# Order of VectorE work in the last attention head: thresholds and first ternary weight blocks ahead of the token sums, and the scale row made in two PSUM banks

## The diff under test

The four token sums are no longer made in one go. VectorE makes the first, then the thresholds, the two ternary blocks of step 0 (gate and up), then `dga`, the first weight sum, the token sums 2 and 3, and the row; token sum 4 follows the transposed output of the last head. On TensorE both row matmuls come at step 22, into banks 6 and 7. The products of step 0 wait for token sum 3 (product 7) and 4 (product 4) one by one, where the first product waited for all four.

```diff
--- before.py
+++ after.py
@@ -778,23 +778,21 @@
                 e.wait_ge(hm_v, n)
                 e.tensor_tensor(out=hmx[:], in0=gs[:, n % 2, :], in1=hmx[:], op=ALU.max).then_inc(hm_v, 1)
 
-        def own_sums():
-            e.wait_ge(xqf_in, 16)
-            e.wait_ge(kv_ev, LAST_FILL)
-            e.tensor_tensor(out=tsum[:, 0, :, :, :].rearrange("p t f c -> p t (f c)"),
-                            in0=own(1, 0).rearrange("p t f c -> p t (f c)"),
-                            in1=own(0, 0).rearrange("p t f c -> p t (f c)"), op=ALU.subtract).then_inc(ts_v, 1)
-            e.wait_ge(ts_v, 1)
-            e.tensor_tensor(out=tsum[:, 1, :, :, :].rearrange("p t f c -> p t (f c)"),
-                            in0=own(1, 1).rearrange("p t f c -> p t (f c)"),
-                            in1=tsum[:, 0, :, :, :].rearrange("p t f c -> p t (f c)"), op=ALU.subtract).then_inc(ts_v, 1)
-            e.tensor_tensor(out=own(1, 0).rearrange("p t f c -> p t (f c)"),
-                            in0=own(1, 1).rearrange("p t f c -> p t (f c)"),
-                            in1=own(1, 0).rearrange("p t f c -> p t (f c)"), op=ALU.subtract).then_inc(ts_v, 1)
-            e.wait_ge(ts_v, 2)
-            e.tensor_tensor(out=tsum[:, 2, :, :, :].rearrange("p t f c -> p t (f c)"),
-                            in0=own(0, 1).rearrange("p t f c -> p t (f c)"),
-                            in1=tsum[:, 1, :, :, :].rearrange("p t f c -> p t (f c)"), op=ALU.subtract).then_inc(ts_v, 1)
+        def token_sum(k):
+            if k == 1:
+                e.wait_ge(xqf_in, 16)
+                e.wait_ge(kv_ev, LAST_FILL)
+                out, in0, in1 = tsum[:, 0, :, :, :], own(1, 0), own(0, 0)
+            elif k == 2:
+                e.wait_ge(ts_v, 1)
+                out, in0, in1 = tsum[:, 1, :, :, :], own(1, 1), tsum[:, 0, :, :, :]
+            elif k == 3:
+                out, in0, in1 = own(1, 0), own(1, 1), own(1, 0)
+            else:
+                e.wait_ge(ts_v, 2)
+                out, in0, in1 = tsum[:, 2, :, :, :], own(0, 1), tsum[:, 1, :, :, :]
+            e.tensor_tensor(out=out.rearrange("p t f c -> p t (f c)"), in0=in0.rearrange("p t f c -> p t (f c)"),
+                            in1=in1.rearrange("p t f c -> p t (f c)"), op=ALU.subtract).then_inc(ts_v, 1)
 
         def weight_scales():
             e.wait_ge(p_f, NF)
@@ -806,7 +804,7 @@
             e.wait_ge(sc_t, 1)
             e.tensor_copy(out=auxs[0:1, 4:6], in_=banks[7][0:1, 0:2]).then_inc(sc_v, 1)
 
-        def weight_rows():
+        def weight_thresholds():
             e.wait_ge(sc_t, 2)
             e.tensor_scalar(out=auxs[:, 8:10], in0=banks[7][:, 0:2], scalar1=1.0 / NW, scalar2=EPS,
                             op0=ALU.mult, op1=ALU.max).then_inc(sc_v, 1)
@@ -823,12 +821,17 @@
                             ).then_inc(sc_v, 1)
             e.wait_ge(sc_v, 9)
             e.reciprocal(out=hlow[:], in_=hlow[:]).then_inc(sc_v, 1)
+
+        def scale_diagonal():
+            e.wait_ge(sc_v, 10)
             for t in range(8):
                 e.tensor_scalar(out=dga[:, t, :], in0=identf[:], scalar1=sgs[:, t:t + 1], scalar2=None,
                                 op0=ALU.mult).then_inc(sg_v, 1)
+
+        def scale_row():
             for half in range(2):
                 e.wait_ge(sg_mm, half + 1)
-                e.tensor_copy(out=sgrow[:, half * 512:(half + 1) * 512], in_=banks[7]).then_inc(sg_row, 1)
+                e.tensor_copy(out=sgrow[:, half * 512:(half + 1) * 512], in_=banks[6 + half]).then_inc(sg_row, 1)
 
         e.wait_ge(qp_ev, 2 * (QCD + FD))
         e.wait_ge(xqs_o[0], 64)
@@ -850,16 +853,21 @@
                     pk += 1
         assert pk == 2 * NV
         weight_scales()
-        own_sums()
-        weight_rows()
+        token_sum(1)
+        weight_thresholds()
         tern_first(0, 0)
         tern_first(0, 1)
+        scale_diagonal()
         s3_sum(0)
+        token_sum(2)
+        token_sum(3)
+        scale_row()
         s2_sum(0)
         s1_sum(0)
         s4_sum(0)
         normalise(HN - 1)
         item_evac(("o", HN - 1, 0), 3)
+        token_sum(4)
         tern_first(1, 0)
         tern_first(1, 1)
         for st in range(FH + 1):
@@ -1182,15 +1190,12 @@
                 e.wait_ge(sc_v, 3)
                 e.matmul(out=banks[7][:, 0:2], lhsT=onesf[0:1, :], rhs=auxs[0:1, 4:6], start=True, stop=True
                          ).then_inc(sc_t, 1)
-            elif t in (14, 18):
-                half = (t - 14) // 4
-                if half == 0:
-                    e.wait_ge(sg_v, 8)
-                else:
-                    e.wait_ge(sg_row, 1)
-                e.matmul(out=banks[7], lhsT=onesf[:],
-                         rhs=dga[:, 4 * half:4 * half + 4, :].rearrange("p t c -> p (t c)"),
-                         start=True, stop=True).then_inc(sg_mm, 1)
+            elif t == 22:
+                e.wait_ge(sg_v, 8)
+                for half in range(2):
+                    e.matmul(out=banks[6 + half], lhsT=onesf[:],
+                             rhs=dga[:, 4 * half:4 * half + 4, :].rearrange("p t c -> p (t c)"),
+                             start=True, stop=True).then_inc(sg_mm, 1)
 
         for n in range(3):
             score(n)
@@ -1227,6 +1232,8 @@
 
         def prod7(n):
             e.wait_ge(ws3_v, n + 1)
+            if n == 0:
+                e.wait_ge(ts_v, 3)
             if n >= 2:
                 e.wait_ge(c21_v, n - 1)
             product(4 + n % 2, ws[:, 2, :, :], own(1, 0), True, m7)
@@ -1249,6 +1256,8 @@
         def prod4(n):
             e.wait_ge(tu_v, n + 1)
             e.wait_ge(s7_s, n + 1)
+            if n == 0:
+                e.wait_ge(ts_v, 4)
             product(4 + n % 2, up_w(n, 1), tsum[:, 2, :, :, :], False, m4)
 
         def prod5(n):
@@ -1258,7 +1267,6 @@
 
         e.wait_ge(xqf_in, 16)
         e.wait_ge(kv_ev, NITEM - 1)
-        e.wait_ge(ts_v, 4)
         e.wait_ge(sg_row, 2)
         for n in range(FH):
             prod1(n)
```

## What the kernel has to compute

```python
x = L0_attn_x                                  # (2, 4096, 2048)
xn = _layernorm(x, axis=-1)
x = x + _L0_attn_ref(xn, ...) + _L0_ffn_ref(xn, w_gate, w_up, w_down)

# attention: 16 heads of 128, causal, latent K/V (512) and latent Q (1536)
q = x @ w_dq.T @ w_uq.T
kv = x @ w_dkv.T @ w_ukv.T
attn = softmax(q @ k^T * SCALE + causal mask); out = (attn @ v) @ w_out.T

# feed-forward, every weight ternary, every activation rounded to 8 bits
scale = clip(mean(abs(w)), EPS, None)
wq = clip(round(w / scale), -1, 1) * scale
s = 127 / clip(max(abs(x), axis=-1), EPS, None)
xq = clip(round(x * s), -128, 127) / s
y = bitlinear(silu(bitlinear(x, w_gate)) * bitlinear(x, w_up), w_down)
```

## Where the time went without the edit

| what | value |
|---|---|
| time, median of 3 runs | 2315.78 us (2256.21 to 2328.6) |
| profiled execution | 2257.33 us; span 2255.8 us on its slowest core |
| spans of the 8 cores | 2235.4 to 2255.8 us, mean granted clock 0.991 to 0.995 |
| busy over the span | TensorE 96%, VectorE 62%, ScalarE 59% |
| granted clock, 840-870 / 870-880 / 880-890 / 890-900 us | 1.00 / 0.78 / 0.88 / 1.00 |
| TensorE busy in 870-880 / 880-890 / 890-900 / 900-910 us | 5.03 / 9.88 / 9.61 / 10.00 us |
| weighted-value matmuls of steps 8 to 14 of the last head | start at 868.52, 869.09, 869.69, 870.26, 870.88, 871.45, 872.07 us |

### Profiler output for the unedited kernel

One profiled execution on the slowest core, in us unless ns is written; L12 is line 12 of the kernel. 1 busy time (PEld: TensorE's weight loads), 2 busy tenths in 40 slices (PEclk: granted clock), 3 DMA queues, 4 the chain that ended last, 5 costly groups with the idle time before them and its releaser, 6 DMA issues.

```text
span 2255.8 us, 41982 instructions; the slowest of 8 cores (2235.4 to 2255.8 us)
## 1 busy us (share of the span) xinstructions
PE 2157.9 (96%) x13596; PEld 1128.6 (50%) x13596; DVE 1406.8 (62%) x2001; ACT 1321.6 (59%) x1603; POOL 122.2 (5%) x230
## 2 busy tenths in 40 slices
PE   3999889999999998999999999999998999999998
PEld 2554434677777775444444444444443444444443
DVE  6873523788888886777777777777765543322221
ACT  3763311777888775777777777777623355332220
POOL 0000110000000000000000000000001000000000
PEclk9999999999999999999999999999999999999999
DMA  9986897898988856999999999999839977965551
GB/s 276 284 196 132 184 195 183 273 288 291 297 293 292 288 198 225 313 305 301 307 305 299 309 308 298 309 304 301 233 90 257 276 270 255 302 228 200 206 200 55
DMA packets 88142, 571.11 MB, mean 253 GB/s; under 512 B 10050, under 2 KB 10050, under 8 KB 25474
## 3 DMA queue, kind: packets, MB, share of 16 engines
q1 hardware_dynamic: 56482, 384.13, 51.9%
q0 software_dynamic: 31456, 184.30, 29.2%
HBM read 547.42 MB, written 48.23 MB: 264 GB/s over the span
## 4 chain that ended last, share of the span: by engine, by line
PE 81%; DMA 8%; DVE 5%; issue 2%; ACT 2%; DVEq 0%; SPq 0%; ACTq 0%; POOL 0%; POOLq 0%
PE pp L1218 34%; PE pp L1339 13%; PE pp L1085 6%; PE pp L1057 4%; PE pp L1170 4%; PE pp L1120 4%; PE pp L1116 4%; PE pp L1277 3%; PE pp L1145 3%; DMA aos<-aob 2%; DMA hpair<-hs 2%; PE pp L1143 2%; DMA xr<-xk 1%; DVE accTw L656 1%; PE pp L1348 1%
## 5 line engine op out<-in xcount | busy, mean ns | idle before, releaser
L497 ACT ACTIVATE ptile<-pp 128x512 bf16<-128x512 f32 (+3 forms) x576 | 305.8, 561 | 126.4 <-PE pp L1149 71.4
L1218 PE MATMUL pp<-xqfm,tw 128*128 128x512 f16 x1024 | 241.9, 379 | 0.2 <-issue 0.2
L1218 PE MATMUL pp<-tsum,ws 128*128 128x512 f16 x1024 | 241.9, 379 | 0.0
L1218 PE MATMUL pp<-xqfm,ws 128*128 128x512 f16 x1024 | 231.6, 379 | 0.0
L554 ACT ACTIVATE td2i<-dst,thr 128x2048 int16<-128x2048 f32 x48 | 96.1, 2002 | 210.0 <-PE pp L1339 158.9
L1170 PE MATMUL pp<-vg,ptile 128*128 128x129 bf16 x2112 | 214.2, 220 | 0.3 <-ACT ptile L497 0.2
L656 DVE TENSOR_REDUCE accTw<-svr 128x1 f32<-128x1024 f32 x160 | 193.6, 1210 | 0.0
L1170 PEld LDWEIGHTS pp<-vg,ptile 128*128 128x128 bf16 x2112 | 153.4, 98 | 63.6 <-issue 7.2
L916 DVE TENSOR_SCALAR td<-td2i 128x2048 bf16<-128x2048 int16 x48 | 33.3, 693 | 216.4 <-ACT td2i L554 216.3
L1339 PE MATMUL pp<-hqa,td 128*128 128x512 bf16 x748 | 163.4, 379 | 1.7 <-DVE hst L989 1.7
L537 ACT ACTIVATE twi<-gst,thr 128x2048 int16<-128x2048 f32 x62 | 124.1, 2002 | 69.3 <-PE pp L1218 69.3
(11 more groups left out here) (190 smaller groups left out, 3435.0 us busy)
## 6 DMA issues: line engine op xcount, KB each, us to landing
gst<-wgt SPq DMA_DIRECT2D x64, 1024.0 KB, 9.2
ust<-wut SPq DMA_DIRECT2D x64, 1024.0 KB, 10.4
dst<-wdt SPq DMA_DIRECT2D x64, 1024.0 KB, 5.7
sgb<-wdt POOLq DMA_DIRECT2D x58, 1024.0 KB, 8.1
svr<-wgt SPq DMA_DIRECT2D x52, 1024.0 KB, 8.6
ssr<-wut POOLq DMA_DIRECT2D x36, 1024.0 KB, 9.8
xr<-xk SPq DMA_DIRECT2D x32, 1024.0 KB, 7.8
hs<-hst POOLq DMA_DIRECT2D x30, 1024.0 KB, 9.1
```

The source lines that it names most:

```text
L497: e.activation(out=ptile[:, n % 4, q0:512], in_=banks[3 + n % 3][:, q0:512], func=AF.Exp, scale=SCALE, bias=EXPB).then_inc(ex_s, 1)
L1218: mm = e.matmul(out=banks[bank_no], lhsT=weights[:, fc, :], rhs=tokens[:, :, fc, :], start=(start and fc == 0), stop=(fc == 7), skip_group ...
```

## Measured

New time over old: 0.9969, so close to no change.

| | before | after |
|---|---|---|
| time, median of 11 runs | 2257.51 us | 2249.09 us |
| ratio after / before, 95% interval | | 0.9969 [0.9957, 0.9981] |
| span of the profiled execution (slowest core) | 2255.8 us (core 4) | 2247.8 us (core 7) |
| TensorE from the weighted-value matmul of step 14 to the first product, 8 cores | 19.00 to 21.09 us, mean 20.18 | 13.62 to 13.65 us, mean 13.64 |
| longest idle time of TensorE in that stretch, 8 cores | 3.90 to 4.97 us | 0.18 to 0.24 us |

The change makes the kernel 0.31% faster, about 7 us by the ratio.

A forecast was written before the change was run, and what follows sets the result against it. TensorE was taken to set the end: 22 steps of 0.59 us and two row matmuls of about 0.9 us make 14.8 us for 20.9 us, saving about 6 us, so 2256 to 2257 us becomes 2250.5 us, range 2243 to 2316.

The forecast's parts named there:

- The wait disappears and the clock stays up: TensorE, last head: no wait for dga (done near 876 us) at step 22 (876.8 us), and the clock does not fall.
- The saving is about 6 us: TensorE from step 14 of the last head to the first product: 14.8 us instead of 20.9 us.
- The forecast stretch: TensorE from step 14 to the first product without the hole: 14.8 us.
- the 22 steps: TensorE's steps between step 14 and the first product, besides the row matmuls, forecast at 0.59 us each.
- Nothing else comes onto the path: VectorE's remaining work still fits: weight sums end near 884 us, token sum 4 near 893 us, just ahead of product 4.
- The way to a slower kernel: Step 0 weights land 13.4 us after issue, delaying dga; TensorE stops at step 22, clock drops: about 2260 us.
- The range: Whole kernel time 2243 to 2316 us around 2250.5 us, reaching up because the three times before spread to 2328.6 us.

## Looking back

### Why the prediction was right

The main cause: before the change TensorE stood idle in the last attention head for 3.90 to 4.97 us, waiting for a diagonal tile that VectorE made behind four token sums, and on all eight cores its granted clock fell to 0.50 in that idle time or just behind it; after it there is no such wait, and the path from step 14 of that head to the first feed-forward product is 13.64 us on average over the cores instead of 20.18 us. Of these 6.5 us the idle time itself is 4.5 us (the mean of the eight cores); the other 2 us fit the low clock: on the slowest core the first row matmul and the four steps behind it took 5.2 us, where one of the two row matmuls after the change (0.89 us) and four steps of 0.59 us make 3.2 us. TensorE sets the time from there on, so the gain comes out at the end: ratio 0.9969 [0.9957, 0.9981], about 7 us.

- *The wait disappears and the clock stays up.* Right. The diagonal was forecast for 876 us, 0.8 us ahead of the row matmuls; it was ready at 875.55 us, 2.44 us ahead of them (877.99 us). The margin came out larger mainly because the ternary blocks ahead of the diagonal did not wait for their weights: from the start of the first token sum to the diagonal VectorE took 9.3 us, where the forecast had 10.6 us. The granted clock was 0.78 and 0.88 in the two 10 us stretches before and 1.00 in both after.
- *The saving is about 6 us.* Right, somewhat small. The forecast stretch was 14.8 us (22 steps of 0.59 us and two row matmuls of 0.9 us); measured were 13.65 us on the slowest core. The term that was mis-sized is the 22 steps: they took 0.54 us on average. Three steps behind the row matmuls ran at 0.44 us, because TensorE makes the row for 1.8 us while ScalarE works off the exponentials of the steps ahead; that pays back 0.45 us of the row matmuls' time. And the last four steps, which have no scores left to make, took 1.63 us instead of 2.36 us; they took 1.65 us before the change too. On the side of before the slowest core (20.90 us) was taken for all; the mean of the cores is 20.18 us.
- *Nothing else comes onto the path.* Right, by 0.30 us in one place: token sum 4 was forecast to end at 893 us, just ahead of product 4, and ended at 893.74 us with product 4 starting at 894.04 us; the distance is 0.29 to 0.30 us on all eight cores, with no idle time of TensorE ahead of product 4. The feed-forward products took 772.2 us for 772.0.
- *The way to a slower kernel* (weights that land late hold up the diagonal) did not happen: the gate weights landed 6.3 to 12.5 us after issue, and VectorE had no gap over 0.17 us between the first token sum and the diagonal on the slowest core.
- *The range* of 2243 to 2316 us was wide above, because three times before spread to 2328.6 us. The mechanism gave no reason for its upper half.

What the forecast did not separate is which part of the change does it. It told of VectorE's new order and TensorE's later step as one. The runs tell them apart: with the row matmuls moved to step 22 in two banks and VectorE's old order, the stretch was 13.99 us and the mean core span 6.6 us below the kernel before, against 7.1 us for the whole change (standard errors 0.35 to 0.64 us). With the new order and the row matmuls back at step 14, a hole of 1.9 to 2.8 us opened and a gain of 2.6 us was left. With the early thresholds and blocks kept and the diagonal pushed back behind two token sums, the hole was 6.7 to 8.0 us and the kernel 2.0 us slower than before. In all four the time follows the length of the stretch, to within 1 us. So the later place of the row matmuls, with their two banks, is enough for nearly all of the gain. The new order adds 0.35 us in the stretch, too little to show in the core spans, and a margin: the diagonal is ready 2.44 us before the row matmuls and VectorE waits 3.28 us for TensorE at the end of the head. With the old order and the row matmuls at step 22 there was no margin: on all eight cores they started 0.14 to 0.15 us after the diagonal was ready, the same delay as behind the hole before, and VectorE had no wait at the end of the head on the slowest core. No run shows what that margin is worth where something comes late. Whether the two banks matter beside the later step was not tried.

The page "PSUM — Partial Sum Buffer" of the Trainium skill, section "Engine vs sequencer instructions", says that VectorE's queue is strictly first in, first out. The traces agree: the diagonal's eight operations started only behind the four token sums of 2.29 us each, though their inputs needed none of these sums. So the hole shrinks either way: with an earlier place of the diagonal in VectorE's queue, which alone left 1.9 to 2.8 us of it, or with a later place of the row matmuls in TensorE's, which alone left 0.3 us at most.

### What to carry to other kernels

When one engine waits for a small result of another, compare two times: when the result is ready and when it is asked for. Asking later, at a step where nothing yet needs the answer, can be worth nearly the whole wait and touches less than reordering the producer's queue. And the price of the idle time is not its length alone: look at the granted clock of the next microseconds. With a hole of 2.42 us on five cores, the four where it fell took 1.2 to 1.7 us longer than the fifth, where it did not.

### What the runs showed of the hardware that was not expected

The clock does not follow the hole's length alone. With the same idle time of 2.42 us the granted clock fell to 0.50, which is 1.2 GHz, on four cores of the kernel with the new order and the row matmuls back at step 14, and stayed at 1.00, 2.4 GHz, on a fifth. On the two cores with shorter holes (1.88 and 1.95 us) it stayed at 1.00 behind them; there it had been at 0.50 ahead of step 14 and had come back before the hole. In the kernel before, the clock of core 0 had fallen already ahead of its hole, behind the smaller gap at the end of the head before (1.81 us, up to 857.23 us):

```profile
859.00:861.00 2.00, 1.68 (x14) 1.07 (x15) 1.38 (x3) 0.94 (x3) 0.00 (x0) 0.50 0.95 393
...
869.00:871.00 2.00, 0.00 (x0) 0.00 (x0) 1.74 (x12) 0.00 (x0) 0.00 (x0) 1.00 0.00 0
...
873.00:875.00 2.00, 1.78 (x11) 1.19 (x11) 0.69 (x1) 1.09 (x2) 0.00 (x0) 0.50 0.00 0
```

It was back at 1.00 from 866 us, ahead of the hole (867.74 to 871.78 us), and fell again behind it. The hole was 4.04 us there for 4.97 us on core 4, the slowest. The earlier gap is still in the changed kernel: TensorE waits 1.8 us for the normalised output of the head before, on the slowest core (7) as on core 0, and on core 0 the clock is 0.50 behind it. The first fence below is that line of the list of waits (total, times, longest), the second the window of core 0.

```profile
PE pp L1119 <- DVE onrm L686: 1.8, 1, 1.8
```

```profile
856.00:858.00 2.00, 1.97 (x16) 0.99 (x14) 1.48 (x2) 0.94 (x3) 0.00 (x0) 0.50 1.11 369
```

The page "TensorE: Matmul & The Clock Gate" of the Trainium skill, section "What's actually happening", gives TensorE two clock levels, 1.2 and 2.4 GHz; the windows of this stretch agree: 0.50 and 1.00 are the levels, and values between stand only where a window holds a change.
